# A graph network on one core: weighted convolution unrolled with indices read in place, four-head attention reordered and its selection and lookups in short floats

### Which function is being tuned?

```python
def _L1_gnn_ref(feat, eweight, W, b, src, dst):
    msg = feat[src] * eweight
    agg = segment_sum(msg, dst, n)
    deg = segment_sum(ones, dst, n)
    return concatenate([agg / maximum(deg, 1.0)[:, None], feat], -1) @ W.T + b

def _gat(x, src, dst, W, a_src, a_dst, b, heads, ch, concat):   # heads = 4, ch = 64
    h = (x @ W).reshape(n, heads, ch)
    es = (h * a_src).sum(-1)
    ed = (h * a_dst).sum(-1)
    e = leaky_relu(es[src] + ed[dst], 0.2)
    m = segment_max(e, dst, n)
    w = exp(e - m[dst])
    den = segment_sum(w, dst, n)
    out = segment_sum(h[src] * (w / den[dst])[:, :, None], dst, n)
    return out.reshape(n, heads * ch) + b
```

### Which lines change?

The weighted convolution's loops of 25 rings become written-out code on GpSimd, VectorE, TensorE and ScalarE. The gathers read their indices where they lie (`SRC`), and GpSimd waits for TensorE's count of finished groups, where it waited for VectorE's copies of indices, which go. In the attention the one-hots lie in memory declared as short float (`float32r`) and the selection and the lookups run in that type: what they select is split in a rounded value and a remainder, each multiplied by itself and added up in PSUM. The remainder of the ends is a new VectorE step (`ends_rest`), behind the exponents; two steps are added to `shifts`. VectorE makes the one-hots of the pass after next ahead of `shifts`, and compares neighbours between the second and the third addition. TensorE turns the relative rows ahead of the lookups, and the one-hots ahead of the scores. ScalarE narrows the one-hots and copies the relative rows ahead of the stores, and makes the masks behind the first store. The gathers of the attention signal other semaphores.

```diff
-        def gather(pool, name, table, width, ng, l=0):
-
-            settle(pool, "pool", l)
-            with pool.Fori(0, ng // 8) as it:
-                for s in range(8):
-                    n = at(ng, l, it * 8 + s)
-                    gate(pool, "pool", sem("idx_ready"), n + rings[name] * 8 + 1)
-                    for c in range(2):
-                        pool.indirect_dma_start(G[:, s, c, 0:width], None, table[:, :],
-                                                bass.IndirectOffsetOnAxis(ap=SLOT[:, s, c:c + 1], axis=0))\
-                            .then_inc(sem(f"gathered{s}"), 16)
+        def gather(pool, name, table, width, ng):
+            pool.wait_ge(sem("idx_ready"), 1)
+            for n in range(ng):
+                if n >= 8:
+                    pool.wait_ge(sem(name + "_agg_done"), n + 1)
+                for c in range(2):
+                    pool.indirect_dma_start(G[:, n % 8, c, 0:width], None, table[:, :],
+                                            bass.IndirectOffsetOnAxis(ap=SRC[:, 2 * n + c:2 * n + c + 1], axis=0))\
+                        .then_inc(sem(f"gathered{n % 8}"), 16)
...
-                    nc.vector.tensor_scalar(SLOT[:, (s + 7) % 8, :], SRC[:, ds(k * 2 + 14, 2)], 0, None, ALU.add)\
-                        .then_inc(sem("idx_ready"), 1)
-
-            settle(dve, "dve", l)
-            with dve.Fori(0, NB) as it:
+            for it in range(NB):
                 ring(it, it)
...
-            settle(pe, "pe", l)
-            with pe.Fori(0, NB) as it:
+            for it in range(NB):
                 ring(it, it)
...
-            settle(act, "act", l)
-            with act.Fori(0, NB) as t:
+            for t in range(NB):
...
-        OHS = [OH, W0B[:, :, :].rearrange("p k f -> p (k f)").rearrange("p (k f) -> p k f", k=8),
-               H[:, 0:4, :].rearrange("p t f -> p (t f)").rearrange("p (k f) -> p k f", k=8)]
+        OHS_R = [RECR[:, k * 1024:(k + 1) * 1024].rearrange("p (k f) -> p k f", k=8) for k in range(3)]
+        OHS = [a.bitcast(FP32) for a in OHS_R]
...
+                whole = lk[:, 1 + 4 * v:5 + 4 * v, :]
+                high, low = LK_R[:, 0, 4 * v:4 * v + 4, :], LK_R[:, 1, 4 * v:4 * v + 4, :]
+                ch.step(nc.vector.tensor_scalar(high, whole, 1.0, None, ALU.mult))
+                nc.vector.tensor_tensor(low, whole, high, ALU.subtract).then_inc(sem("g1_lk_split"), 1)
...
+            def ends_rest(half):
+                dve.wait_ge(sem("g1_ends_copied"), half + 1)
+                nc.vector.tensor_tensor(ENDS_R[:, 1, :].rearrange("p (k a h) -> p a k h", a=2, h=heads),
+                                        psE[:, 0, 0:16 * heads].rearrange("p (a k h) -> p a k h", a=2, h=heads),
+                                        ENDS_R[:, 0, :].rearrange("p (k a h) -> p a k h", a=2, h=heads),
+                                        ALU.subtract).then_inc(sem("g1_ends_split"), 1)
...
             for half in range(HALVES):
                 if half + 1 < HALVES:
                     segments(half + 1)
                 exponents(half)
+                if half + 1 < HALVES:
+                    ends_rest(half + 1)
                 messages(half)
+                if half + 2 < HALVES:
+                    onehots(half + 2)
                 if half + 1 < HALVES:
                     shifts(half + 1)
-                if half + 2 < HALVES:
-                    onehots(half + 2)
-                for u in range(4):
-                    add_up(half, u)
+                add_up(half, 0)
+                add_up(half, 1)
                 if half + 2 < HALVES:
                     neighbours(half + 2)
+                add_up(half, 2)
+                add_up(half, 3)
...
             def select(half):
                 pe.wait_ge(sem("g1_ends_copied"), half + 1)
+                pe.wait_ge(sem("g1_ends_split"), half + 1)
                 for k in range(8):
-                    last = nc.tensor.matmul(psE[:, 1, k * 2 * heads:(k + 1) * 2 * heads], OHS[half % 3][:, k, :],
-                                            V["ends"][:, :, k, :], start=True, stop=True)
+                    for part in range(2):
+                        last = nc.tensor.matmul(psE[:, 1, k * 2 * heads:(k + 1) * 2 * heads], OHS_R[half % 3][:, k, :],
+                                                ENDS_R[:, part, k * 2 * heads:(k + 1) * 2 * heads],
+                                                start=(part == 0), stop=(part == 1))
...
             def lookups(half):
                 pe.wait_ge(sem("g1_oht_ready"), half + 1)
-                pe.wait_ge(sem("g1_lk_ready"), half + 1)
+                pe.wait_ge(sem("g1_lk_split"), half + 1)
                 for k in range(8):
-                    last = nc.tensor.matmul(psL[:, k * 2 * heads:(k + 1) * 2 * heads], oht[:, k, :],
-                                            lk[:, 1 + 4 * (half % 2) + k // 2, :], start=True, stop=True)
+                    for part in range(2):
+                        last = nc.tensor.matmul(psL[:, k * 2 * heads:(k + 1) * 2 * heads], OHT_R[:, k, :],
+                                                LK_R[:, part, 4 * (half % 2) + k // 2, :],
+                                                start=(part == 0), stop=(part == 1))
...
                     ends(half + 1)
                     select(half + 1)
                 sums(half, (0, 1))
+                if half + 2 < HALVES:
+                    relatives(half + 2)
                 if half + 1 < HALVES:
                     lookups(half + 1)
                 sums(half, (2, 3))
                 if half + 2 < HALVES:
-                    relatives(half + 2)
+                    transposes(half + 2)
                     score_rows(half + 2)
-                    transposes(half + 2)
...
                 weights(half)
                 if half + 1 < HALVES:
                     destinations(half + 1)
-                store(half)
                 if half + 2 < HALVES:
                     narrow(half + 2)
                     relatives(half + 2)
+                store(half, (0,))
+                if half + 2 < HALVES:
                     masks(half + 2)
+                store(half, (1, 2, 3))
+                if half + 2 < HALVES:
                     widen(half + 2)
```

More of the change, by code:

```diff
@@ L488, in gat_views, with rows_sem, rows_here @@
             return v
+        flat_afr = AFR[:, :, :, :].rearrange("p a s d -> p (a s d)")
+        OHT_R = flat_afr[:, 960:1984].rearrange("p (k f) -> p k f", k=8)
+        LK_R = RECR[:, 3072:3072 + 128].rearrange("p (a u h) -> p a u h", a=2, u=8)
+        ENDS_R = RECR[:, 3200:3200 + 128].rearrange("p (a r) -> p a r", a=2)
         G3 = [ARENA[:, k:k + 8 * W260].rearrange("p (u c f) -> p u c f", u=4, c=2) for k in (0, 8 * W260, 7488)]
+        def rows_sem(k):
+            return sem(f"gathered{k % 12}")
+        def rows_here(k):
+            return 32 * (k // 12 + 1 + (NG // 8 if k % 12 < 8 else 0))
         def heads_pool(pool):
@@ L497, in heads_pool @@
                                             bass.IndirectOffsetOnAxis(ap=SRC[:, 2 * k + c:2 * k + c + 1], axis=0))\
-                        .then_inc(sem(f"g1_rows{k % 12}"), 16)
+                        .then_inc(rows_sem(k), 16)
         def heads_dve(dve):
@@ L510, in onehots @@
                 nc.vector.tensor_scalar(V["rel"][:, half % 2, :, :], rel.broadcast_to([P, 8, heads]), 1.0, None, ALU.mult)
-                nc.vector.tensor_tensor(OHS[half % 3][:, :, :], iota[:, :].unsqueeze(1).broadcast_to([P, 8, P]),
+                nc.vector.tensor_tensor(OHS_R[half % 3], iota[:, :].unsqueeze(1).broadcast_to([P, 8, P]),
                                         rel.broadcast_to([P, 8, P]), ALU.is_equal).then_inc(sem("g1_oh_ready"), 1)
@@ L589, in heads_dve @@
             segments(0)
+            ends_rest(0)
             shifts(0)
@@ L626, in score_rows @@
                 for u in range(4):
-                    pe.wait_ge(sem(f"g1_rows{4 * (half % 3) + u}"), 32 * (half // 3 + 1))
+                    pe.wait_ge(rows_sem(4 * half + u), rows_here(4 * half + u))
                 col = G3[half % 3][:, :, :, 0:w].rearrange("p u c (h e) -> p (u c) h e", h=heads)[:, :, :, d]
@@ L707, in widen @@
                 act.wait_ge(sem("g1_oht_done"), half + 1)
-                nc.scalar.copy(oht[:, :, :].rearrange("p k f -> p (k f)"), psX[:, :].bitcast(BF16))\
+                nc.scalar.copy(OHT_R.rearrange("p k f -> p (k f)"), psX[:, :].bitcast(BF16))\
                     .then_inc(sem("g1_oht_ready"), 1)
@@ L712, in ends @@
                 act.wait_ge(sem("g1_ends_done"), half + 1)
-                nc.scalar.copy(V["ends"].rearrange("p a k h -> p (a k h)"), psE[:, 0, 0:16 * heads])\
+                nc.scalar.copy(ENDS_R[:, 0, :].rearrange("p (k a h) -> p a k h", a=2, h=heads),
+                               psE[:, 0, 0:16 * heads].rearrange("p (a k h) -> p a k h", a=2, h=heads))\
                     .then_inc(sem("g1_ends_copied"), 1)
@@ L728, in weights, with store @@
```

(7 more changed lines are left out.)

### Where does the old version spend its time?

The page is one execution under the profiler, slowest core; times in us unless marked ns, Lnnn a source line. Parts: engine busy times, 40 slices in busy tenths (PEclk is TensorE's granted clock), DMA queues, the critical chain, the costliest instruction groups (busy, mean ns, idle before and its releaser), DMA issues.

```text
span 5075.7 us, 71407 instructions
## 1 busy us (share of the span) xinstructions
PE 4044.9 (80%) x20336; PEld 3259.6 (64%) x20336; DVE 2753.5 (54%) x8929; ACT 1822.2 (36%) x4001; POOL 1406.5 (28%) x1527
## 2 busy tenths in 40 slices
PE   3777799998588887989898998956877787745776
PEld 1111487787477765979788887945666666634665
DVE  5999422213777765141322313155666656679997
ACT  2887422222000003333333333312333333316886
POOL 2445510000577760000000000005544444402332
PEclk7555799999777768989899999976666656667888
DMA  4333344221333350312222131312222222300111
GB/s 125 97 97 99 79 127 130 70 78 55 103 104 105 104 94 24 108 58 86 73 73 85 62 104 40 111 34 73 65 62 61 61 59 61 58 26 26 49 50 39
DMA packets 225285, 382.35 MB, mean 75 GB/s; under 512 B 64880, under 2 KB 169041, under 8 KB 224843
## 3 DMA queue, kind: packets, MB, share of 16 engines
q1 hardware_dynamic: 153992, 246.75, 14.8%
q0 software_dynamic: 60192, 125.34, 10.6%
q10 hardware_dynamic: 10784, 6.46, 0.5%
HBM read 304.49 MB, written 73.90 MB: 75 GB/s over the span
## 4 chain that ended last, share of the span: by engine, by line
PE 52%; DVE 21%; issue 5%; ACT 4%; SPq 3%; DMA 2%; DVEq 2%; POOL 0%; ACTq 0%; POOLq 0%
PE psO L1087 15%; PE psO L658 6%; PE psO L1082 6%; PE psE L641 4%; PE psE L1046 3%; PE psL L649 3%; DVE OH L1396 3%; PE psO L226 3%; DVE ARENA L1431 2%; PE psO L1091 2%; SPq L961 2%; PE psE L1057 1%; PE psL L1051 1%; PE psX L1051 1%; DMA adjacency_blocks<-ARENA 1%
## 5 line engine op out<-in xcount | busy, mean ns | idle before, releaser
L1087 PE MATMUL psO<-ACCR,AFR 128*128 128x256 f32 x3125 | 764.7, 287 | 0.0
L169 POOL DMA_INDIRECT ARENA<-source_rows,SLOT x464 | 443.1, 955 | 772.6 <-issue 715.3
L1128 DVE SCALAR_TENSOR_TENSOR H<-psO,st,H 128x256 f32<-128x256 f32 x175 | 84.7, 484 | 1006.7 <-PE psO L1091 788.9
L496 POOL DMA_INDIRECT ARENA<-source_rows,SRC x464 | 476.0, 1026 | 528.7 <-DVE WL L568 395.2
L1087 PEld LDWEIGHTS psO<-ACCR,AFR 128*128 128x128 f32 x3125 | 587.4, 188 | 4.8 <-issue 1.7
L1082 PE MATMUL psO<-ACC,ARENA 128*128 128x257 f32 (+1 forms) x2500 | 549.8, 383 | 17.5 <-ACT ARENA L992 17.5
L996 ACT CAST AFR<-ARENA 128x3200 fp32r<-128x3200 uint16 x125 | 358.1, 2869 | 538.1 <-PE psO L1091 538.1
L1082 PEld LDWEIGHTS psO<-ACC,ARENA 128*128 128x128 f32 x2500 | 477.2, 191 | 89.0 <-ACT ARENA L992 22.5
L226 PE MATMUL psO<-ARENA,OHW 128*128 128x256 f32 x928 | 355.7, 521 | 163.2 <-DVE ATT L200 161.5
L290 POOL COPY OH<-X 128x256 f32 (+1 forms) x25 | 10.2, 409 | 1475.4 <-DVEq L1904 1445.1
L1087 PE MATMUL psO<-RECR,AFR 128*128 128x256 f32 x1750 | 417.6, 281 | 0.0
(11 more groups left out here) (445 smaller groups left out, 8224.6 us busy)
## 6 DMA issues: line engine op xcount, KB each, us to landing
ARENA<-adjacency_blocks SPq DMA_DIRECT2D x150, 800.0 KB, 4.3
adjacency_slots<-ARENA SPq DMA_DIRECT2D x405, 100.0 KB, 1.8
ARENA<-adjacency_slots SPq DMA_DIRECT2D x200, 100.0 KB, 1.9
adjacency_blocks<-ARENA SPq DMA_DIRECT2D x25, 800.0 KB, 3.5
WL<-adjacency_blocks SPq DMA_DIRECT2D x19, 800.0 KB, 4.3
ARENA<-source_rows,SLOT POOLq DMA_INDIRECT x464, 2.8
ARENA<-source_rows,SRC POOLq DMA_INDIRECT x464, 2.8
REC<-adjacency_blocks SPq DMA_DIRECT2D x6, 800.0 KB, 4.3
```

The source lines that it names most:

```text
L169: pool.indirect_dma_start(G[:, s, c, 0:width], None, table[:, :], bass.IndirectOffsetOnAxis(ap=SLOT[:, s, c:c + 1], axis=0))\
L496: pool.indirect_dma_start(G3[(k // 4) % 3][:, k % 4, c, :], None, tab260[:, :], bass.IndirectOffsetOnAxis(ap=SRC[:, 2 * k + c:2 * k + c + ...
L1087: nc.tensor.matmul(psO[:, n % 2, 0:F], AFR[:, n % 2, s, :], rows, start=(s == 0 and part == 0), stop=False)
```

### How long did it take before?

| | before |
|---|---|
| time, median of 3 runs | 5078.66 us (5076.84 to 5080.98) |
| profiled execution, its own time | 5077.58 us |
| profiled execution, span | 5075.7 us |
| busy: TensorE / its weight loads | 4044.9 us (80%) / 3259.6 us (64%) |
| busy: VectorE / ScalarE / GpSimd | 2753.5 us (54%) / 1822.2 us (36%) / 1406.5 us (28%) |
| mean granted TensorE clock | 0.794 |
| gathers of the weighted convolution (L169) | 464, from 1300.7 to 1883.8 us |
| selection of the attention (L641) | from 3449.8 to 4456.1 us |

### What did the forecast say?

TensorE's work plus an idle gap was taken to bound the attention, GpSimd the weighted convolution. 5078.7 - 75 - 5 = 4999 us, said as 4997 for a little more clock; 8 times in 10 between 4935 and 5050 us.

### Did it help?

The kernel now needs 3.3% less time.

| | before | after |
|---|---|---|
| time, median | 5077.75 us (4 runs) | 4906.35 us (4903.5 to 4922.47, 4 runs) |
| ratio | | 0.9669, 95% interval 0.9647 to 0.9691 |
| profiled execution, span | 5075.7 us | 4904.9 us |
| attention, from the first to the last record of the selection | 3449.8 to 4456.1: 1006.3 us | 3450.1 to 4285.1: 835.0 us |
| granted clock in the attention | 0.62 | 0.70 |

The kernel became 171 us faster, and the attention alone became 171.3 us shorter: from one selection to the next a pass took 17.60 us on average before and 14.59 us after. The forecast of 4997 us, with a range down to 4935 us, was too slow.

A forecast was written before the change was run, and what follows sets the result against it.

The forecast's parts named there:

- What bounds the stage: In the four-head attention TensorE sets the pace: 14.2 us of work in the pass shown, then nearly idle for 5.1 us.
- The length of the new gap: TensorE's gap before each attention selection, estimated at 3.3 us after the reordering; net gain 1.4 us a low-clock pass.
- The mean over the passes: In the attention, a mean gain of 1.3 us a pass times 58 passes: 75 us.
- The clock: A fuller TensorE may be granted a little more clock: 4997 us said instead of the summed 4999 us.
- Passes with a high clock: In the attention VectorE gates the lookups, behind one-hots (1.6 us) and split (0.4 us); about 0.6 us gain is left.
- Short floats save no matrix time: In the attention's selection, 8 selections cost 16 records in full floats; two short-float parts of 8 are 16 again.
- The convolution: Weighted convolution, bound by GpSimd's gathers 1.26 us apart; dropping VectorE's copy of indices brings 3 to 8 us, say 5.
- The way to the other side: In the attention, lookups delayed 2 us a pass and remainder eating the saved gap: 58 times +0.6 us, 5115 us; slower: 0.09.

### Why the prediction missed: the gap was sized rightly, the clock was not

The kernel became 171 us faster (5077.75 to 4906.35 us, ratio 0.9669), all of it in the four-head attention, whose 57 passes (four groups each, from one selection to the next) went from 17.60 to 14.59 us on average. The main cause is the reordering: with the selection and lookups put back to full floats, and so with the new order and the unrolled convolution alone, the kernel took 4935.54 us against 5079.49, which is 144 us of the gain, and with the convolution alone it was only 7 us faster. The reordering takes preparation off the idle gap of TensorE before each selection. Point by point:

- **What bounds the stage: right.** The prediction had TensorE's work and one idle gap make up a pass. The pass of 19.27 us before had 14.1 us of TensorE and a gap of 5.1 us, in which ScalarE's cast, the relative rows, the neighbours and the mask hung on the last store.
- **The length of the new gap: right.** It was estimated at 3.3 us; in a pass at the low clock (selection, lookups and sums all at 1.2 GHz) the trace shows 3.29 us from the last sum to the next selection, with the remainder of the ends as the last link. The gain of such a pass was put at 1.4 us and measured 1.66 us (19.27 to 17.61), since the transpose that moved ahead of the lookups takes 0.21 us and not the 0.4 us that were taken off for it. Times 57 that is an estimate of 95 us, against the 75 us that were entered. Sorted by kind it comes out nearly the same: 29 passes of 17 us or more at 1.66 us and 28 shorter ones at 1.6 us (15.87 to 14.25 on average).
- **The mean over the passes: not worked out.** The 75 us were 1.3 us times 58, as the mean of 1.4 us for slow passes and 0.6 for quick ones. With the 29 slow and 28 quick passes of the kernel before, that mean is 1.0 us, or 58 us in all. Luck brought the entered term nearer to the 95 us.
- **The clock: this term was mis-sized, and it is the miss.** It was entered with 2 us for the whole kernel. What is left of the 171 us beyond those 95 us is 76 us: 23 passes that changed from the slow kind to the quick one. By TensorE's busy time it is more: that fell from 799.2 to 704.8 us, by 94 us, for the same 3420 records, and its idle time by 77 us. So the clock's part is 76 to 94 us, by either count an estimate. The granted clock of the attention went from 0.62 to 0.70.
- **What moves the clock: shown in part.** Before, the selection behind the gap of 5.1 us never once left the low level of 1.2 GHz (no record under 361 ns of 928). That filling the gap raises the clock is shown by a run that changed nothing else: the old kernel with seven useless products in each gap took 5013.55 us against 5079.49, its clock in the attention rose to 0.74, and the selection behind the gap shrank from 3.58 to 1.95 us. The Trainium skill has a mechanism for it ("TensorE: Matmul & The Clock Gate", section "What's actually happening"): a monitor throttles the engine by how busy it has been recently, to one of two rates. The run with the filling agrees with that. But a shorter gap doesn't always bring the clock up: in the new order with full floats a pass at the low clock has the shortest gap of all (2.7 us, 17.07 us a pass), and yet the clock of the attention is 0.63 in the profiled execution, and six such passes in a row stayed at 0.50 with TensorE busy for 95 of 102 us.
- **Passes with a high clock: wrong.** They were expected to gain only 0.6 us, since VectorE, with one-hots and split ahead, would gate the lookups. TensorE's waits for the split are 6.7 us in all 57 passes. The gap shrank in these passes too: in the one from 3461.87 to 3477.92 us before it is 5.2 us long, in the one from 3636.77 to 3650.42 us after 3.1 us. The passes under 17 us are 1.6 us shorter on average, and 37 of 57 are below 14.2 us, where 1 was.
- **Short floats save no matrix time: right, but incomplete.** Two parts of 8 short-float products are 16 records, and at the low clock they take what 8 full-float products took (3.54 to 3.55 against 3.58 us, and 3.21 us for the lookups in both). With everything else left as before, the short floats cost 27 us (5106.77 against 5079.49); in the new order the kernel that has them is about 29 us faster, although its pass at the low clock is 0.54 us longer (17.61 against 17.07). A run with full-float products and the short floats' VectorE steps kept took 4914.13 us against 5078.55 (0.9688), with the clock at 0.70 and nearly the same sequence of pass lengths. So this part of the gain goes with the timing of these steps, which changes when the clock rises, and not with the type of the products. It wasn't foreseen.
- **The convolution: its bound was right, its 5 us are not shown.** GpSimd starts 464 gathers 1.26 us apart looped and 1.25 us written out (583.1 us before, 580.2 us after). With it alone changed the kernel took 5072.42 against 5079.49 us (ratio 0.9986, interval 0.9974 to 0.9997). That looks like the 5 us that had been entered, but it is luck: in that kernel's profiled execution the attention begins only 1.0 us earlier than before (3448.8 against 3449.8 us), in the kernel after 0.3 us later (3450.1 us), and the rest lies in the attention, whose code that run left alone.
- **The way to the other side did not happen.** The slower outcome was to come from the one-hots and the split delaying the lookups by 2 us a pass, and from the remainder eating the saved gap. The lookups were not delayed: at the low clock they follow TensorE's own work without a wait. The remainder costs 0.54 us of a pass at the low clock and not the whole of what was saved. (The 5115 us named for this way don't follow from its own figures: 58 times 0.6 us on 5078.7 us is 5113.5 us.)

What stays open: which of the moves inside the reordering closed the gap most. The cast alone, moved ahead of the stores in the old order, shortened a pass at the low clock by 1.1 us and the kernel by 33 us; the other moves were not tried alone. Nor is it settled why a shift of half a microsecond a pass meets a good pattern of the clock in one order and a bad one in another, and why six passes in a row can stay at the low level with a gap of only 2.7 us.

### What carries over to other kernels?

When a stage alternates between dense TensorE work and an idle gap, and its granted clock lies between the two levels, look at a shorter gap twice: once for the time it takes away, and once for the clock that it may give back; here the two were about 95 and 76 us. The second part isn't sure: in the same order with full floats a still shorter gap left the clock at 0.63, and a range for such a change has to hold both outcomes. Look at the shortest record of the first product behind the gap: if it never shows the short duration, each pass starts at the low clock. Where passes of two lengths alternate as the clock changes, a difference of 20 to 30 us between two variants says little about the instructions that were changed; keep their timing and swap only the instructions before crediting one of them.

### What did the runs show that was not expected?

- Added work made the kernel faster: 783 records more in the attention (3420 to 4203) and 66 us less time, at a clock of 0.74 instead of 0.62.
- The same code of the attention took 1006.3 us in one kernel and 985.6 us in another that differed only ahead of it, with a granted clock of 0.62 and 0.63.
- A piece taken off the chain can be given back in part by the clock: 1.1 us less in a pass at the low clock, 60 us over the passes, brought 33 us, while 38 passes instead of 29 took 17 us or more.
- TensorE can be busy for 95 of 102 us and be granted the low level throughout, in passes of 17.07 us with a gap of 2.7 us each; passes with a gap of 3.1 us took 13.6 us, at a high clock for a part.
- A short-float product with 8 columns costs one record of the same length as each of the two records of a full-float one (244 to 356 ns in the selection, against 256 to 383 ns, by the clock), so splitting a value in two short floats neither saves nor costs TensorE time.
